# Earlier loads, a full-width coordinates' product, and two orders swapped in five turns of an attention loop

## The chip, the cores and the metric

The kernel runs on one core of a Trainium2 chip. The metric is the device time of one execution in microseconds; the number quoted is the median of three runs. Engines are named as the profile names them: PE (TensorE matmuls), PEld (its weight loads), DVE (VectorE), ACT (ScalarE), POOL (GpSimd), SP (SyncE, which here only issues loads and stores).

## The reference

A small vision tower over 32 images of 49 tokens, 128 channels, all in float32:

```python
patches = images cut in 16x16 patches                  # (32, 49, 768)
x = patches @ W_patch + b_patch + pos_embed            # (32, 49, 128)
coords, spinor = x @ W_coord + b, x @ W_spinor + b     # 8 and 4 columns
x = (coords @ W_embed + b) * sum(spinor**2) + x
h = (layernorm(x) * gamma + beta) @ W_out + b_out
h = h + attention(layernorm(h))                        # 8 heads of 16, band of 0.1 added to the scores
h = h + experts(layernorm(h))                          # 2 shared, 64 routed, top 6
```

`attention` is softmax(q k / 4 + band) v per image and head, with row maxima taken off ahead of the exponentials.

## The kernel before

Channels lie on the 128 partitions, tokens along the free dimension. The 1568 tokens are four chunks of 392 (8 images). The order of the work on each engine is written out by hand, and the engines keep step by semaphores alone.

**Front.** SP issues all loads in one queue: the first third of the patch weights (`wpatch`, k-tiles 0 and 1 of 6), the same k-tiles of the patches of chunk 0 (`pat`), a wait until the first of these has landed (L287, `sp.wait_ge(s_wpatch, 16)`), then the rest of both, two small pieces of `weights`, the patches of chunk 1, a small embedding matrix, and 256 KB of constants (`cst`: identity, centring and mean matrices). After a wait for the last patches of chunk 0 come those of chunk 2, after a wait for those of chunk 1 those of chunk 3, and then the remaining weights and constants. `pat` is 1176 KB a chunk.

PE runs the patch product of a chunk (`patch_product`, L379, 6 k-tiles of 128x128 weights by 392 columns; each float32 matmul appears as two records). Between chunks it fits the stages of earlier chunks in a wavefront (`START`): `spinors_coordinates` (L409, one product with 40 columns of weights: 4 spinor columns, a gap, and 8 coordinate columns from 32 on), `manifold` (L417 and L418, weights of 8 and 4 rows), `centre` (L423), `variance` (L430), and later `tokenizer_out` (L434, L435) and `queries_keys` (L441, L442). A small transpose that folds two matrices (`fold_first`, L395, it needs `cst`) runs just ahead of the patch product of chunk 2. ACT, DVE and POOL take each stage's output.

**Turns.** Attention goes over 16 pairs of images. In turn n the engines do, each in its own order:

- PE: `scores(n)` (L458 band, L460), `weigh_values(n-3)` (L480), `transpose_probs(n-2)` (L469), then `project_v(n-1)` (L451), with other stages in between in later turns (`project_out`, L500, first at the end of turn 6; in turn 5 also `folded_value_bias`, L389).
- DVE: `sums(n-1)` (row sums of the exponentials, L1044, and their reciprocals, L1046), then `shift(n)` (row maxima, L1035, then scores less maxima, L1039).
- ACT: `take_oT(n-3)` (L824), `take_probsT(n-2)` (L802), `exponentials(n)` (L808), `take_v(n-1)` (two masked copies of the value rows, L816), and in turns 3 to 6 a copy of expert weights behind them.
- POOL: `fetch(n+1)` (keys by head, L1230), `normalise(n-1)` (L1238), and in turns 4 to 7 a split of expert weights (L1246 or L1250).

`take_v(n-1)` waits for `project_v(n-1)`, and since the value rows have one bank of PSUM, `project_v(n)` waits for `take_v(n-1)`. `scores(n)` waits for `fetch(n)` and for `shift(n-2)`. From turn 7 on the router of finished chunks is woven in. After the turns the experts run in a loop of 33 pairs to the end.

Of the kernel before, what the change touches and what calls it, by code (L numbers as in the profile page):

```python
# [29 lines left out]
P = 128  # L30
# [4 lines left out]
KT = CHANNELS * PATCH * PATCH // P  # L35
DC, DS = 8, 4
HEADS, HD = 8, 16
# [8 lines left out]
CW = CI * SEQ  # L46
PW = 2 * SEQ
PAIRS = IMAGES // 2
# [8 lines left out]
W_SPINCO, W_OUT, W_Q, W_K, W_V, W_O, W_ROUTER, W_EMBED = 0, 40, 168, 296, 424, 552, 1064, 1128  # L57
V0 = W_EMBED + 128
CO_AT = 32
# [5 lines left out]
C_IDENT, C_CENTER, C_MEAN, C_ONES, C_BANDQ = 0, 128, 256, 384, 512  # L65
# [5 lines left out]
def build(nc, patches, w_patch, weights, consts, experts, gate_scratch, out):  # L71
    ctx = ExitStack()
    with ctx:
        def sb(name, shape, dt=F32):
            return ctx.enter_context(nc.sbuf_tensor(name, shape, dt))

        def sem(name):
            return ctx.enter_context(nc.semaphore(name))
# [4 lines left out]
        cst = sb("cst", [P, CCOLS])  # L83
# [3 lines left out]
        x0, xenh = qbuf[:, :, 0, :], qbuf[:, :, 1, :]  # L87
# [68 lines left out]
        bA, bB = (bank[2], bank[1], bank[5], bank[0]), (bank[3], bank[4], bank[6], bank[7])  # L156

        b_v, b_s, b_pT, b_o = bank[1], bank[2:4], bank[4], bank[5:7]
# [7 lines left out]
        s_wpatch, s_weights, s_consts = sem("wpatch_in"), sem("weights_in"), sem("consts_in")  # L166
# [10 lines left out]
        cs_mm, spinco_ready = sem("cs_mm"), sem("spinco_ready")  # L177
# [42 lines left out]
        def w(a, n, rows=P):  # L220
            return wts[0:rows, a:a + n]

        def c_(a, n, rows=P):
            return cst[0:rows, a:a + n]
# [55 lines left out]
        @block.sync  # L280
        def _(sp):
            def load_patches(c, k, arrived):
                sp.dma_start(pat[:, k, chunk[c]], patches[:, k, chunk[c]]).then_inc(arrived, 16)

            sp.dma_start(wpatch[:, 0:2, :], w_patch[:, 0:2, :]).then_inc(s_wpatch, 16)
            load_patches(0, slice(0, 2), s_pat[0])
            sp.wait_ge(s_wpatch, 16)  # L287
            sp.dma_start(wpatch[:, 2:KT, :], w_patch[:, 2:KT, :]).then_inc(s_wpatch_rest, 16)
            load_patches(0, slice(2, 4), s_pat_rest[0])
            load_patches(0, slice(4, KT), s_pat_rest[1])  # L290

            sp.dma_start(wts[:, 0:W_Q], weights[:, 0:W_Q]).then_inc(s_weights, 16)
            sp.dma_start(wts[:, V0:WCOLS], weights[:, V0:WCOLS]).then_inc(s_weights, 16)
            load_patches(1, slice(0, KT), s_pat[1])
            sp.dma_start(wembed[CO_AT:CO_AT + DC, :], weights[0:DC, W_EMBED:V_COORD + 1]).then_inc(s_embed, 16)
            sp.dma_start(cst[:, 0:C_BANDQ], consts[:, 0:C_BANDQ]).then_inc(s_consts, 16)

            sp.wait_ge(s_pat_rest[1], 16)
            load_patches(2, slice(0, KT), s_pat[2])
            sp.wait_ge(s_pat[1], 16)  # L300
            load_patches(3, slice(0, KT), s_pat[3])
            sp.dma_start(wts[:, W_Q:V0], weights[:, W_Q:V0]).then_inc(s_weights_rest, 16)
            sp.dma_start(cst[:, C_BANDQ:CCOLS], consts[:, C_BANDQ:CCOLS]).then_inc(s_consts_rest, 16)

            sp.wait_ge(wo_blank, 1)
            for h in range(HP):
                for m in range(2):
                    at = (2 * h + m) * HD
                    sp.dma_start(wo[at:at + HD, m, :], weights[h * HD:(h + 1) * HD, W_O:W_O + 2 * P]).then_inc(s_wo, 16)
            for s in range(2):  # L310
                sp.dma_start(wraw[:, s, :], experts[s]).then_inc(s_wraw[s], 16)

            def load_gates(j, s):

                for e in range(2):
                    sp.dma_start(gbc[e * FF:(e + 1) * FF, s, :],
                                 bcast(gate_scratch[bass.ds(2 * j + e, 1), :].rearrange("a n -> (a n)"), 0, FF)).then_inc(s_gbc[s], 16)

            def refill_weights(p, s):

                sp.wait_ge(wgu_low, p - 1)
                sp.wait_ge(wd_low, p - 1)
                sp.dma_start(wraw[:, s, :], experts[bass.ds(p, 1), :, :].rearrange("a p n -> p (a n)")).then_inc(s_wraw[s], 16)

            def refill_gates(j, s):

                sp.wait_ge(hid_ready, CH * (j - GS + 2))
                load_gates(j, s)

            refill_weights(2, 0)  # L330
            refill_weights(3, 1)


            def store_gates(c):
                sp.wait_ge(gateT_ready, c + 1)
                sp.dma_start(gate_scratch[:, chunk[c]], gateT[:, c, :]).then_inc(gate_stored[c], 16)

            def load_first_gates(c):
                sp.wait_ge(gate_stored[c], 16)
                for j in range(c // 2, 2):  # L340
                    for e in range(2):
                        sp.dma_start(gbc[e * FF:(e + 1) * FF, j, chunk[c]],
                                     bcast(gate_scratch[2 * j + e, chunk[c]], 0, FF)).then_inc(s_gfirst[c], 16)

            for c in range(CH):
                store_gates(c)
                load_first_gates(c)
            for j in range(2, GS):
                load_gates(j, j)
            with sp.Fori(0, XP // GS - 1) as r:  # L350
                for v in range(GS):
                    refill_weights(GS * r + (GS + v), v % 2)
                    refill_gates(GS * r + (GS + v), v)
            refill_weights(XP, 0)
            for c in range(CH):
                sp.wait_ge(result_ready, c + 1)
                sp.dma_start(out[:, chunk[c]], result[:, c, :]).then_inc(s_out, 16)
            sp.wait_ge(s_out, 16 * CH)
# [3 lines left out]
        def _(pe):  # L362
# [3 lines left out]
            pe.wait_ge(s_wpatch, 16)  # L366

            def patch_product(c):
                if c == 2:
                    fold_first()  # L370
                pe.wait_ge(s_pat[c], 16)
                if c == 3:
                    pe.wait_ge(fold_ready, 2)
                for k in range(KT):
                    if c == 0 and k == 2:
                        pe.wait_ge(s_wpatch_rest, 16)
                    if c == 0 and k in (2, 4):
                        pe.wait_ge(s_pat_rest[k // 2 - 1], 16)
                    last = pe.matmul(bA[c][:, 0:CW], wpatch[:, k, :], pat[:, k, chunk[c]], start=(k == 0), stop=(k == KT - 1))  # L379
                last.then_inc(x0_mm, 1)  # L380

# [10 lines left out]
            def fold_first():  # L392

                pe.wait_ge(s_consts, 16)
                pe.transpose(bA[3][:, P:2 * P], w(W_OUT, P), c_(C_IDENT, P)).then_inc(woutT_mm, 1)  # L395
# [7 lines left out]
            def spinors_coordinates(c):  # L403
                if c == 0:
                    folded_beta()
                if c == 1:
                    fold_second()
                pe.wait_ge(x0_ready, c + 1)
                pe.matmul(bB[c][0:CO_AT + DC, 0:CW], w(W_SPINCO, CO_AT + DC), x0[:, c, :], start=True, stop=True).then_inc(cs_mm, 1)  # L409

            def manifold(c):

# [314 lines left out]
        def _(act):  # L727
# [103 lines left out]
                    take_probsT(n - 2, n % 2)  # L831

            def end(n):
                if n < PAIRS:
                    exponentials(n, n % 2)
                if 1 <= n <= PAIRS:
                    take_v(n - 1, (n - 1) % 2)

            def attend(n):
                begin(n)  # L840
                end(n)
# [128 lines left out]
        def _(dve):  # L970
# [58 lines left out]
                      lambda c: norm(1, c, xn[:, chunk[c]]), take_k)  # L1029


            def shift(j, s):
                dve.wait_ge(scores_mm, j + 1)
                sc = b_s[s][0:PW, 0:CW].rearrange("p (a b) -> p a b", a=HEADS)
                dve.tensor_reduce(smax[:, s, :], sc, AX_X, ALU.max).then_inc(smax_ready, 1)  # L1035
                dve.wait_ge(smax_ready, j + 1)
                if j >= 2:
                    dve.wait_ge(probs_ready, j - 1)
                dve.tensor_tensor(sshift[:, s, :].rearrange("p (a b) -> p a b", a=HEADS), sc, bcast(smax[:, s, :], 2, SEQ),  # L1039
                                  ALU.subtract).then_inc(sshift_ready, 1)  # L1040
# [9 lines left out]
                dve.scalar_tensor_tensor(h2[:, chunk[c]], b_out[c][:, 0:CW], bproj[:, :], h1[:, chunk[c]], ALU.add, ALU.add).then_inc(h2_ready, 1)  # L1050

            def begin(n):
                if 1 <= n <= PAIRS:
                    sums(n - 1, (n - 1) % 2)

            def end(n):
                if n < PAIRS:
                    shift(n, n % 2)
                if n == 5:
                    dve.wait_ge(biasmm_ready, 2)  # L1060
                    dve.tensor_tensor(bproj[:, :], b_out[0][:, 0:1], w(V_BO, 1), ALU.add).then_inc(bias_ready, 1)
# [358 lines left out]
```

## Time and profile before

| | |
|---|---|
| median of 3 runs | 344.21 us (344.13 to 344.43) |
| the profiled execution | 344.38 us, span 342.6 us |
| PE busy | 329.4 us (96%) |
| POOL, DVE, ACT busy | 259.0, 227.4, 210.4 us |
| front (loads, tokenizer, queries and keys) | 0 to 51 us |
| turns of attention | 51 to 112 us |

Matmuls are pipelined: a busy PE is not one at its peak, and the start to start distance of two matmuls is the time that one takes from the next. Every start in a row of the timeline is in microseconds from the span's beginning.

### The profile page before, as it was taken

How to read it: one execution, taken by the hardware profiler on the slowest of the kernel's cores; microseconds unless marked ns; L12 is line 12 of the kernel's file. 1: busy time of each engine (PE TensorE's matmuls, PEld its weight loads, DVE VectorE, ACT ScalarE, POOL GpSimd, SP SyncE). 2: the span in 40 equal slices, each digit the busy share in tenths (PEclk: the TensorE clock that was granted, in tenths of full speed). 3: DMA queues.
4: the chain of work that ended last, by engine and by line, in shares of the span. 5: the costliest groups of instructions: out<-in, count | busy, mean ns of one | idle time of the engine just before them, and what ended most of it. 6: DMA issues, size and time to landing. Idle time of an engine off the chain costs nothing.

```text
span 342.6 us, 7162 instructions
## 1 busy us (share of the span) xinstructions
PE 329.4 (96%) x1967; PEld 280.6 (82%) x1967; DVE 227.4 (66%) x467; ACT 210.4 (61%) x491; POOL 259.0 (76%) x271
## 2 busy tenths in 40 slices
PE   7999998999999999999999999999999999999994
PEld 3553446777887878999999999999999999999993
DVE  0134898768786896676666767667676676766765
ACT  1126886766676666566576665756666566675662
POOL 1000446776666776999999999999999999999992
PEclk9999999999999999999999999999999999999997
DMA  7960000000002217966655765655666666566102
GB/s 233 369 213 2 0 1 1 23 27 3 0 3 61 60 37 175 236 163 164 170 134 141 164 161 121 178 156 129 151 174 142 142 168 153 128 166 165 36 0 94
DMA packets 15872, 39.77 MB, mean 116 GB/s; under 512 B 2280, under 2 KB 11504, under 8 KB 15856
## 3 DMA queue, kind: packets, MB, share of 16 engines
q1 hardware_dynamic: 15856, 39.58, 44.3%
q8 instruction: 8, 0.13, 0.1%
q14 instruction: 8, 0.07, 0.1%
HBM read 38.36 MB, written 1.20 MB: 115 GB/s over the span
## 4 chain that ended last, share of the span: by engine, by line
PE 75%; DVE 7%; POOL 5%; ACT 5%; issue 3%; DMA 3%; SPq 1%; DVEq 0%; POOLq 0%; ACTq 0%
PE bank L609 19%; PE bank L600 13%; PE bank L602 12%; PE bank L601 12%; PE bank L379 4%; POOL hid L1291 3%; PE bank L460 2%; DMA pat<-patches 2%; PE bank L500 2%; PE bank L469 1%; PE bank L480 1%; PE bank L451 1%; DVE prod L1122 1%; PE bank L570 1%; PE bank L417 1%
## 5 line engine op out<-in xcount | busy, mean ns | idle before, releaser
L1291 POOL TENSOR_TENSOR hid<-prod,pat 128x392 f32<-128x392 f32 x128 | 144.5, 1148 | 13.7 <-DVE prod L1122 11.6
L1128 DVE TENSOR_TENSOR hidl<-hid,hidh 128x392 fp32r<-128x392 f32 x132 | 85.7, 650 | 65.2 <-ACT hidh L891 34.0
L891 ACT ACTIVATE hidh<-hid 128x392 fp32r<-128x392 f32 x132 | 69.8, 529 | 68.1 <-POOL hid L1291 67.9
L600 PE MATMUL bank<-x2h,wh 128*128 128x392 f32 x264 | 93.2, 353 | 0.0
L602 PE MATMUL bank<-x2h,wl 128*128 128x392 f32 x264 | 90.1, 341 | 0.0
L601 PE MATMUL bank<-x2l,wh 128*128 128x392 f32 x264 | 89.9, 341 | 0.0
L1122 DVE TENSOR_TENSOR prod<-bank,act_g 128x392 f32<-128x392 f32 x132 | 73.9, 560 | 2.3 <-ACT act_g L885 2.0
L885 ACT ACTIVATE act_g<-bank 128x392 f32<-128x392 f32 x132 | 64.6, 490 | 8.2 <-PE bank L602 7.1
L600 PEld LDWEIGHTS bank<-x2h,wh 128*128 128x128 f32 x264 | 49.5, 188 | 4.8 <-issue 0.7
L601 PEld LDWEIGHTS bank<-x2l,wh 128*128 128x128 f32 x264 | 49.8, 189 | 0.0
L609 PE MATMUL bank<-hidh,wh 128*128 128x392 f32 x132 | 47.8, 362 | 1.9 <-DVE hidl L1128 1.5
L602 PEld LDWEIGHTS bank<-x2h,wl 128*128 128x128 f32 x264 | 49.5, 188 | 0.0
L609 PE MATMUL bank<-hidl,wh 128*128 128x392 f32 x132 | 45.3, 343 | 0.0
L609 PE MATMUL bank<-hidh,wl 128*128 128x392 f32 x132 | 45.3, 343 | 0.0
L1216 POOL TENSOR_TENSOR sq<-rstd 128x392 f32<-128x392 f32 x8 | 7.0, 869 | 41.6 <-ACT rstd L759 41.6
L1246 POOL TENSOR_TENSOR wl<-wraw,wh 128x256 fp32r<-128x256 f32 x33 | 32.1, 972 | 1.0
L609 PEld LDWEIGHTS bank<-hidh,wh 128*128 128x128 f32 x132 | 24.8, 188 | 8.1 <-DVE hidl L1128 3.1
L609 PEld LDWEIGHTS bank<-hidh,wl 128*128 128x128 f32 x132 | 25.1, 190 | 0.0
L1250 POOL TENSOR_TENSOR wl<-wraw,wh 128x128 fp32r<-128x128 f32 x33 | 25.0, 758 | 0.0
L609 PEld LDWEIGHTS bank<-hidl,wh 128*128 128x128 f32 x132 | 25.0, 189 | 0.0
L1238 POOL TENSOR_TENSOR probs<-probs,rsum 98x392 f32<-98x392 f32 x16 | 14.0, 878 | 9.8 <-DVE rsum L1046 8.4
L379 PE MATMUL bank<-pat,wpatch 128*128 128x392 f32 x48 | 17.9, 521 | 1.2 <-DMA pat<-patches 1.1
(145 smaller groups left out, 414.6 us busy)
## 6 DMA issues: line engine op xcount, KB each, us to landing
pat<-gate_scratch SPq DMA_DIRECT2D x60, 392.0 KB, 5.2
wraw<-experts SPq DMA_DIRECT2D x33, 192.0 KB, 2.4
pat<-patches SPq DMA_DIRECT2D x3, 1176.0 KB, 7.1
pat<-patches SPq DMA_DIRECT2D x3, 392.0 KB, 4.8
pat<-gate_scratch SPq DMA_DIRECT2D x12, 98.0 KB, 2.8
out<-xman SPq DMA_DIRECT2D x4, 196.0 KB, 1.9
wts<-weights SPq DMA_DIRECT2D x1, 544.0 KB, 8.1
gate_scratch<-pat SPq DMA_DIRECT2D x4, 98.0 KB, 2.1
```

The costliest lines, as they stand in the source:

```text
L379: last = pe.matmul(bA[c][:, 0:CW], wpatch[:, k, :], pat[:, k, chunk[c]], start=(k == 0), stop=(k == KT - 1))
L600: pe.matmul(b[:, 0:CW], wh[:, hs, a:a + P], x2h[:, c, :], start=True, stop=False)
L601: pe.matmul(b[:, 0:CW], wh[:, hs, a:a + P], x2l[:, c, :], start=False, stop=False)
L602: last = pe.matmul(b[:, 0:CW], wl[:, hs, a:a + P], x2h[:, c, :], start=False, stop=True)
L609: last = pe.matmul(b_sum[c][:, 0:CW], x[:, hs, a:a + P], y[:, slot, :], start=False, stop=True, skip_group_check=True)
L885: act.activation(act_g[:, s, :], b_gu[banks][0][:, 0:CW], ACT.Silu).then_inc(actg_ready, 1)
L891: act.activation(hidh[:, slot, :], hid[:, s, :], ACT.Copy).then_inc(hidh_ready, 1)
L1122: dve.tensor_tensor(prod[:, s, :], b_gu[banks][1][:, 0:CW], act_g[:, s, :], ALU.mult).then_inc(prod_ready, 1)
L1128: dve.tensor_tensor(hidl[:, slot, :], hid[:, s, :], hidh[:, slot, :].bitcast(F32), ALU.subtract).then_inc(hidl_ready, 1)
L1246: pool.tensor_tensor(wl[:, hs, 0:2 * P], wraw[:, hs, 0:2 * P], wh[:, hs, 0:2 * P].bitcast(F32), ALU.subtract).then_inc(wgu_low, 1)
L1250: pool.tensor_tensor(wl[:, hs, 2 * P:], wraw[:, hs, 2 * P:], wh[:, hs, 2 * P:].bitcast(F32), ALU.subtract).then_inc(wd_low, 1)
L1291: pool.tensor_tensor(hid[:, s, :], prod[:, s, :], gate, ALU.mult).then_inc(hid_ready, 1)
```

## The change

Three edits in three places:

1. SP no longer waits for the first weights ahead of the rest of the loads, and the load of `cst` moves from ahead of the patches of chunk 2 to behind them. To go with it, `fold_first` (which needs `cst`) moves from ahead of the patch product of chunk 2 to its middle.
2. The product for spinors and coordinates is 128 columns of weights wide in place of 40. Its other 88 columns are a part of the neighbouring matrix; nobody reads what they give.
3. In turns 2 to 6 DVE takes the maxima of turn n ahead of the sums of turn n-1, and ACT copies the value rows of turn n-1 ahead of the exponentials of turn n.

```diff
             load_patches(0, slice(0, 2), s_pat[0])
-            sp.wait_ge(s_wpatch, 16)
             sp.dma_start(wpatch[:, 2:KT, :], w_patch[:, 2:KT, :]).then_inc(s_wpatch_rest, 16)
...
-            sp.dma_start(cst[:, 0:C_BANDQ], consts[:, 0:C_BANDQ]).then_inc(s_consts, 16)
 
             sp.wait_ge(s_pat_rest[1], 16)
             load_patches(2, slice(0, KT), s_pat[2])
+            sp.dma_start(cst[:, 0:C_BANDQ], consts[:, 0:C_BANDQ]).then_inc(s_consts, 16)
...
             def patch_product(c):
-                if c == 2:
-                    fold_first()
...
+                    if c == 2 and k == KT // 2:
+                        fold_first()
...
-                pe.matmul(bB[c][0:CO_AT + DC, 0:CW], w(W_SPINCO, CO_AT + DC), x0[:, c, :], start=True, stop=True).then_inc(cs_mm, 1)
+                pe.matmul(bB[c][:, 0:CW], w(W_SPINCO, P), x0[:, c, :], start=True, stop=True).then_inc(cs_mm, 1)
...
             def end(n):
+                if 2 <= n < 7:
+                    take_v(n - 1, (n - 1) % 2)
                 if n < PAIRS:
                     exponentials(n, n % 2)
-                if 1 <= n <= PAIRS:
+                if n == 1 or 7 <= n <= PAIRS:
                     take_v(n - 1, (n - 1) % 2)
...
-            def shift(j, s):
+            def maximum(j, s):
                 dve.wait_ge(scores_mm, j + 1)
                 sc = b_s[s][0:PW, 0:CW].rearrange("p (a b) -> p a b", a=HEADS)
                 dve.tensor_reduce(smax[:, s, :], sc, AX_X, ALU.max).then_inc(smax_ready, 1)
+
+            def shift(j, s):
+                sc = b_s[s][0:PW, 0:CW].rearrange("p (a b) -> p a b", a=HEADS)
                 dve.wait_ge(smax_ready, j + 1)
...
             def begin(n):
+                if 2 <= n < 7:
+                    maximum(n, n % 2)
                 if 1 <= n <= PAIRS:
                     sums(n - 1, (n - 1) % 2)
 
             def end(n):
                 if n < PAIRS:
+                    if not 2 <= n < 7:
+                        maximum(n, n % 2)
                     shift(n, n % 2)
```

## Rows read from the trace of the kernel before

**Rows 1.** The page, the chain that ended last, by engine.

```profile
PE 75%; DVE 7%; POOL 5%; ACT 5%; issue 3%; DMA 3%; SPq 1%; DVEq 0%; POOLq 0%; ACTq 0%
```

**Rows 2.** SP's waits in the first 40 us: total, times, longest (us).

```profile
SPq L288 <- DMA wpatch<-w_patch: 1.2, 1, 1.2
```

**Rows 3.** Stretches of the front: engines busy, PEclk, DMA share, GB/s (last column).

```profile
4.00:5.00 1.00, 0.83 (x4) 0.61 (x3) 0.00 (x0) 0.00 (x0) 0.00 (x0) 1.00 0.71 167
6.00:7.00 1.00, 1.00 (x3) 0.34 (x1) 0.00 (x0) 0.00 (x0) 0.00 (x0) 1.00 1.05 387
```

**Rows 4.** Timeline of PE and PEld, first 17 us: start, duration, line, [idle before].

```profile
4.75 2.49 PE L379 MATMUL bank<-pat,wpatch 128*128 128x392 f32 x4 [0.17 <-DMA pat<-patches]
8.20 2.87 PE L379 MATMUL bank<-pat,wpatch 128*128 128x392 f32 x8 [0.95 <-DMA pat<-patches]
12.76 3.59 PEld L379 LDWEIGHTS bank<-pat,wpatch 128*128 128x128 f32 x12 [0.80 <-DMA pat<-patches]
16.81 0.27 PE L395 MATMUL bank<-cst,wts 128*128 128x128 f32 x1
```

**Rows 5.** Timeline of PE, 28 to 33 us: products of neighbouring stages.

```profile
28.73 0.93 PE L423 MATMUL bank<-qbuf,cst 128*128 128x392 f32 x2
29.59 0.85 PE L409 MATMUL bank<-qbuf,wts 128*40 128x392 f32 x2
31.23 0.93 PE L423 MATMUL bank<-qbuf,cst 128*128 128x392 f32 x2
31.99 0.82 PE L430 MATMUL bank<-sq,cst 128*128 128x392 f32 x2
```

**Rows 6.** By tile, weight loads of 40 and 128 columns: ns min/median/max, first and last.

```profile
L409 PEld LDWEIGHTS bank<-qbuf,wts x8: 113/114/116, 11.8 to 29.6; 128*40 128x40 f32 x8
L423 PEld LDWEIGHTS bank<-qbuf,cst x8: 186/188/189, 28.7 to 35.9; 128*128 128x128 f32 x8
```

**Rows 7.** The chain that ended last, turn 2: start, us, what.

```profile
57.93 0.53 DVE smax L1035
58.47 0.58 DVE sshift L1039
59.07 0.53 ACT probs L808
```

**Rows 8.** Timeline of all engines around turn 3.

```profile
57.96 0.42 PE L458 MATMUL bank<-bandk,bandq 98*98 98x392 f32 x1
58.09 0.84 POOL L1238 TENSOR_TENSOR probs<-probs,rsum 98x392 f32<-98x392 f32 x1 [0.78 <-DVE rsum L1046]
58.89 0.86 POOL L1230 TENSOR_TENSOR khead<-xman,cst 128x392 f32<-128x392 f32 x1
58.98 0.38 PE L480 MATMUL bank<-probsT,vimg 98*32 98x49 f32 x16
59.29 0.54 PE L469 MATMUL bank<-cst,probs 98*98 98x98 f32 x4
59.51 0.61 ACT L816 ACTIVATE vimg<-bank,cst 98x128 f32<-98x128 f32 x2
59.64 0.56 DVE L1044 TENSOR_REDUCE ssum<-probs 98x8 f32<-98x392 f32 x1 [0.60 <-ACT probs L808]
60.17 0.46 PE L451 MATMUL bank<-wts,xn 128*98 128x128 f32 x2 [0.34 <-ACT vimg L816]
```

**Rows 9.** Timeline of PE in a later turn, where L451 waits for nothing.

```profile
77.14 0.54 PE L469 MATMUL bank<-cst,probs 98*98 98x98 f32 x4
77.52 0.38 PE L451 MATMUL bank<-wts,xn 128*98 128x128 f32 x2
```

**Rows 10.** Timeline, extra work of turns 4 to 6 and the first output projection.

```profile
63.74 0.50 PE L389 MATMUL bank<-wts 128*128 128x1 f32 x4
63.75 0.73 POOL L1246 TENSOR_TENSOR wl<-wraw,wh 128x256 fp32r<-128x256 f32 x1
67.91 1.59 PE L500 MATMUL bank<-oT,wo 128*128 128x196 f32 x8
```

## The prediction

> **What bounds the kernel now.** I read the page's chain first: PE holds three quarters of it [rows 1]. Each of the three edits therefore counts only where PE, in the front or in turns 2 to 6, waits for something else or spends more than it must. From the turns on, everything hangs on semaphores of earlier work; no transfer comes at a fixed time. So a front or a turn that ends earlier by some amount should carry that amount to the end, if PE's start of the next stretch moves by it.
>
> Then the waits and the stretches of the first microseconds. SP stands 1.2 us before it issues the third load [rows 2]; between 4 and 5 us the loads move 167 GB/s, two microseconds later 387 [rows 3]. PE waits for patches three times: ahead of the first products, 0.95 us ahead of k-tile 2 of chunk 0, and until 12.76 for chunk 1 [rows 4].
>
> Then the chain in the turns. From 57 to 67 us it repeats one cycle, 2.43 us a turn, on DVE and ACT: sums and reciprocal 0.72 us, maxima 0.54, shift 0.60, exponentials 0.57, and sums again [rows 7, 8]. The reader should see that the maxima need only the scores, which PE finished long before, yet stand behind the sums. PE waits in the same turns for the value copies (L451) [rows 8].
>
> **The loads.** Removing SP's wait brings all later issues forward by 1.2 us, but the rate of transfer, not the issue, sets when chunk 1 lands. What is gained is the hole in the stream: (387 - 167) / 387 = 0.57 us in that one microsecond. The bounds are 0 (the first patches land later because others now stand close behind them, and give it back) and 1.2 (the issue counts in full). I take 0.6. For chunk 0 the gain is the smaller one, since PE must still finish its first four matmuls at 7.24, 0.95 us ahead of the wait's end; it needs the rest only to keep ahead of chunk 1. The first ten matmuls run at twice the distance of later ones: 2.49 us for four against 2.87 for eight [rows 4], 1.2 GHz against 2.4, though the clock column reads 1.00. One of the eight may now fall into the slow part, 0.33 us; between PE's end of chunk 0 and 12.76 there is some 0.3 us of room for it (its 40-column product, at 11.8, is the only work between).
>
> `cst` behind the patches of chunk 2 lets these land 262 KB / 387 GB/s = 0.68 us earlier. PE reaches them at 16.2 in place of 16.8, so this removes a wait that the first edit would have made; worth 0 by itself. `cst` itself is then complete by about 16.1 (the same bytes as before the first products of chunk 2, 0.6 earlier), and the moved transpose asks for it six matmuls into chunk 2, near 18.2: 2 us of cover. If that cover were gone PE would wait with its product half done, and chunk 2 and all behind it would be late by the difference. The transpose itself (at most 0.27 us, [rows 4]) costs the same in either place. DVE copies its result before `fold_second` at about 20: 1.5 us of cover. SP has one issue more ahead of its wait for chunk 1, which lands three microseconds later; nothing there.
>
> **The wide product.** Four products of 40 columns become four of 128. From a 128-wide product to the 40-wide one the pair ahead takes 0.86 us (28.73 to 29.59); between two 128-wide ones it takes 0.76 (31.23 to 31.99) [rows 5]. So each product on PE's path gives 0.10 us. Chunk 0's hides behind the load of chunk 1; three remain: 0.3 us. The Trainium skill, "TensorEngine Tiling (Array Packing)", section "Tiling Modes", Key Properties, says that changing the tiling mode drains the engine; the 0.10 is what such a drain would look like here. Against the change speaks the weight load: 114 ns for 40 columns, 188 for 128 [rows 6]. Not hidden, its 74 ns twice for three products would cost 0.44 us and leave the edit at -0.14; in rows 5 the 188-ns loads of L430 fit in the 0.33 us a matmul takes, so I count them as hidden. Bounds: 0.14 lost, 0.4 gained. The Trainium skill, "TensorE: Matmul & The Clock Gate", section "Step-by-step: what each phase is for", has the weight load grow with the column count, which is what would make the product slower if nothing ran beside it; the load rows agree with it in direction. The moving columns stay 392, ACT reads the same rows, and the bank is written full width with nobody else in it.
>
> **The turns.** Without the maxima in the cycle, DVE and ACT could turn in 2.43 - 0.54 = 1.89 us. Other queues then bind. PE's own work in a turn: scores 1.02 (57.96 to 58.98), weighing 0.31, transposes 0.38 (77.14 to 77.52), values 0.22 = 1.93 [rows 8, 9]. POOL's: 0.80 (58.09 to 58.89) + 0.81 = 1.61, and 0.7 or 0.4 more in turns 4 to 6 [rows 8, 10]. The new ACT order puts the copies (0.5 us to the next start) ahead of the exponentials, and these copies wait for PE's value product, which stands behind the transposes of n-2, which wait for POOL. That cycle spans two turns: sums 0.57, reciprocal and its hand-over 0.88, POOL 0.84, transposes 0.57 to ACT's copy of them, 0.47, values 0.5 = 3.85, or 1.92 a turn. So it does not bind above PE.
>
> I wrote out starts with these distances, each engine in its order:
>
> - Turn 2: PE as before (its value product at 57.75 waits for a copy in the old order). Values copied 58.26, exponentials 58.76 in place of 59.07.
> - Turn 3: scores at 57.96 as before; maxima 59.09, which now push the sums from 59.33 to 59.63; value product 59.67 in place of 60.17; exponentials 60.95.
> - Turn 4: scores 59.88; POOL normalises until 61.35, transposes 61.41, values 61.79; exponentials 62.95.
> - Turn 5: scores wait for POOL's keys, 62.22; L389 adds 0.44; values 64.27; exponentials 65.43.
> - Turn 6: POOL's split delays the keys, scores 64.81; values 66.52; the projection L500 follows at 66.74 in place of 67.91. Exponentials 67.80, where five turns of 2.43 gave 68.79.
>
> PE enters turn 7 earlier by 1.17 us, ACT and DVE by 0.99, POOL by 0.4. POOL idles in turn 8 and catches up. In turn 7 the residual's sum on DVE ends at 69.65 and PE wants it at 69.79, so PE's 1.17 just survives. Sum for the turns: 1.17. Bounds: 0.3 (turn 2's gain alone is passed on, because the longer ACT queue and POOL's splits take the rest) and 1.4.
>
> **Sum.** 0.6 + 0.3 + 1.17 = 2.07 us off 344.38, the profiled execution (span 342.6 and 1.8 around it), that is 342.3; it stood 0.17 above the median, so the median goes to 342.2 (rounded).
>
> **Rivals.**
>
> - *The copies hold the exponentials.* If the value product is ready later than I wrote (POOL's splits, maxima in front of the sums), the cycle over two turns grows. At 2.25 us a turn the turns give 0.18 x 5 = 0.9 less what turn 2 keeps, about 0.5: 343.0 to 342.8. For it: two margins were under 0.15 us. Against: PE's wait for the copies, 0.34 to 0.5 a turn, goes in any case.
> - *The loads give nothing.* Others close behind the first patches delay these: 0.3 + 1.17 = 1.5, so 342.7. For it: chunk 0's remaining patches arrive late against the bytes moved (PE waits until 8.20 with the stream full since 5); against: chunk 1 is bound by bytes.
> - *PE's clock rises later.* Before, PE was busy nearly throughout from 1.23 to 7.24 and was fast from 8.20. If the first patches land 0.6 us later the idle stretch ahead of them grows, and all twelve matmuls of chunk 0 may run slow: it ends 2.1 us later, chunk 1 begins at 14.6, 1.85 late, against 1.5 gained: 344.6. With six slow matmuls of chunk 1 also, 2.0 more: 346.5. It decides once more than one matmul of chunk 1 is slow.
> - *The wide product costs*: its loads not hidden, 0.44 less than forecast: 342.6.
>
> **How the numbers follow.** Chances: forecast with small variants 0.53, the wide product that costs 0.05, the copies 0.13, the loads 0.12, the clock 0.08 (most of it slower), and 0.09 that several small losses leave less than can be told from no change. About 0.2% (0.7 us) is what a measurement of this kernel can tell. Faster 0.80, same 0.12, slower 0.08. Range 341.5 to 343.7: the low end takes 1.2 for the loads and 1.4 for the turns, the high end a loss at the front beside a gain of 0.5 in the turns.
>
> **What would show it.** Loads: the hole between 4 and 5 us filled; chunk 1's products begin near 12.2. Product: 0.76 in place of 0.86 ahead of L409. Together L441's first product some 0.9 earlier. Turns: PE no longer waits for the value copies in turns 3 to 6, exponentials 1.9 to 2.4 us apart, and the first L500 follows the first scores 1.2 us sooner than before. Wrong: PE's first products slow beyond 8.2, a wait for `cst` inside chunk 2, or exponentials that wait for the copies and still come 2.4 apart.

## The result and the profile after

Over 20 executions of each, the changed kernel takes 342.99 us in the median (341.15 to 345.54), the kernel before 344.96 (343.58 to 351.23). The ratio is 0.995, 95% interval 0.9926 to 0.9974: faster by 1.7 us, between 0.9 and 2.6. The ratio leaves out four executions of the kernel before, of over 349 us, in which it ran in a slower state; the other 16 have a median of 344.62. The forecast was 342.2, range 341.5 to 343.7, from a kernel shown at 344.21 in three executions; over 20 that kernel stands 0.75 higher, and the changed one 0.8 above the forecast. The two profiled executions stand at 344.38 and 342.24 (spans 342.6 and 340.4), so 2.1 to 2.2 us apart, against 2.07 in the sum.

**The loads.** SP's wait of [rows 2] has gone from its list. A stretch of the changed kernel, columns as in [rows 3]:

```profile
4.00:5.00 1.00, 0.66 (x4) 0.52 (x3) 0.00 (x0) 0.00 (x0) 0.00 (x0) 1.00 1.05 360
```

The hole between 4 and 5 us is filled, 360 GB/s in place of 167. PE's timeline, which answers to [rows 4]:

```profile
4.80 1.55 PE L378 MATMUL bank<-pat,wpatch 128*128 128x392 f32 x4 [0.34 <-DMA pat<-patches]
7.38 2.87 PE L378 MATMUL bank<-pat,wpatch 128*128 128x392 f32 x8 [1.03 <-DMA pat<-patches]
12.07 6.19 PE L378 MATMUL bank<-pat,wpatch 128*128 128x392 f32 x18 [0.16 <-DMA pat<-patches]
```

The products of the first patches begin 0.05 us later, those of the rest of chunk 0 0.82 us earlier, chunk 1's first product begins at 12.07 in place of 12.76, and the moved transpose waits for nothing (it begins at 18.10, 0.11 us ahead of the next product, as it did in its old place).

**The product.** The same stages as in [rows 5, 6]:

```profile
27.91 0.93 PE L422 MATMUL bank<-qbuf,cst 128*128 128x392 f32 x2
28.67 0.82 PE L408 MATMUL bank<-qbuf,wts 128*128 128x392 f32 x2
```
```profile
L408 PEld LDWEIGHTS bank<-qbuf,wts x8: 186/190/192, 11.0 to 28.7; 128*128 128x128 f32 x8
```

From L422 to L408 it takes 0.76 us in place of 0.86, though each weight load takes 190 ns in place of 114. PE's weight loads, the kernel before and the changed one, show what the 0.10 us are:

```profile
29.59 0.15 PEld L409 LDWEIGHTS bank<-qbuf,wts 128*40 128x40 f32 x2 [0.56 <-issue]
```
```profile
28.34 0.52 PEld L408 LDWEIGHTS bank<-qbuf,wts 128*128 128x128 f32 x2
```

Before, the first load of the narrow product began at 29.59, with its product: PE had finished nothing of it during the matmul ahead. The wide one begins at 28.34, 0.33 us ahead of its product, while that matmul runs. The scores of turn 0 begin at 50.63, before 51.59: the front gives 0.96 us, 0.69 of it ahead of chunk 1 and 0.27 behind.

**The turns.** PE's waits and starts, to be held against [rows 8, 10] with the front's 0.96 us taken off:

```profile
58.71 0.39 PE L450 MATMUL bank<-wts,xn 128*98 128x128 f32 x2
58.99 0.39 PE L457 MATMUL bank<-bandk,bandq 98*98 98x392 f32 x1
63.83 0.42 PE L457 MATMUL bank<-bandk,bandq 98*98 98x392 f32 x1 [0.21 <-POOL khead L1238]
65.76 1.49 PE L499 MATMUL bank<-oT,wo 128*128 128x196 f32 x8
66.95 0.48 PE L457 MATMUL bank<-bandk,bandq 98*98 98x392 f32 x1
```

No value product of turns 3 to 6 waits for the copies any more, and the first projection starts 2.15 us earlier, 1.19 of it made in the turns. The chain of waits shows who took over, POOL, its normalising and the keys behind it:

```profile
59.48 0.84 POOL probs L1246
60.32 0.81 POOL khead L1238
...
62.97 0.82 POOL khead L1238
```

From the scores of turn 7 (66.95 after 69.20) to the experts every start of PE that I compared is 2.23 to 2.26 us earlier. Nothing is given back or added later.

### The profile page after: what moved, and what is told of

Same layout as the page of the kernel before. It is cut to its first block, busy times and chain, and to the rows that moved or that the text cites. A ratio compares the mean times of both kernels' runs of the same rounds, so it can differ in the third digit from the quotient of the medians.

```text
span 340.4 us, 7162 instructions
## 1 busy us (share of the span) xinstructions
PE 327.5 (96%) x1967; PEld 280.6 (82%) x1967; DVE 227.0 (67%) x467; ACT 210.7 (62%) x491; POOL 258.5 (76%) x271
## 4 chain that ended last, share of the span: by engine, by line
PE 74%; POOL 8%; DVE 6%; issue 4%; ACT 4%; DMA 2%; SPq 1%; POOLq 0%; DVEq 0%; ACTq 0%
PE bank L608 19%; PE bank L599 13%; PE bank L601 12%; PE bank L600 12%; PE bank L378 4%; POOL hid L1299 3%; DMA pat<-patches 2%; PE bank L459 2%; PE bank L499 2%; POOL khead L1238 1%; PE bank L468 1%; POOL probs L1246 1%; PE bank L479 1%; DVE prod L1130 1%; PE bank L569 1%
## 5 line engine op out<-in xcount | busy, mean ns | idle before, releaser
L378 PE MATMUL bank<-pat,wpatch 128*128 128x392 f32 x48 | 16.9, 500 | 1.5 <-DMA pat<-patches 1.5
```

## The experiments

The totals of single executions scatter over four microseconds (the last section shows one reason), so I judge by distances in the profile: chunk 1's first product to tell the loads; from there to the scores of turn 0 (38.83 us before, 38.56 after) for the product; from the scores of turn 0 to those of turn 7 (17.61 before, 16.32 after) for the turns. The distance from chunk 1 to the scores of turn 0 holds one load, the patches of chunk 2, which come late in some executions (below).

**Each edit alone.** The loads:

```diff
-            sp.wait_ge(s_wpatch, 16)
...
(the constants behind the patches of chunk 2, the fold in its middle)
```

> The kernel before with the loads' edit alone (no wait of SP ahead of the third load, the constants behind the patches of chunk 2, the fold in the middle of chunk 2). Theory, the three edits add up: chunk 1's first product begins at 12.07 in place of 12.76, everything behind it is 0.69 us earlier, scores of turn 0 at 50.90 (before 51.59), those of turn 7 at 68.51 (before 69.20). Rival, the loads' gain needs the shorter turns or is taken back in the wavefront: scores of turn 0 at 51.3 or later. Rival, the fold in the middle waits for constants: more than 0.4 us between two products of chunk 2.

Measured: chunk 1 at 11.86, scores of turn 0 at 50.69, of turn 7 at 68.30; the two distances are 38.83 and 17.61, as before. Ratio 0.9979 (0.9935 to 1.0024). The loads' gain passes through whole in the profile; in the total a single edit of this size can't be told from no change.

```diff
-                pe.matmul(bB[c][0:CO_AT + DC, 0:CW], w(W_SPINCO, CO_AT + DC), x0[:, c, :], ...
+                pe.matmul(bB[c][:, 0:CW], w(W_SPINCO, P), x0[:, c, :], ...
```

> The kernel before with the 128-column product alone. Theory: nothing for chunk 0, which waits for patches, then some 0.09 us for each of three products: scores of turn 0 at 51.32 (before 51.59), turn 7 at 68.93. Rival, weight loads that are not hidden: scores of turn 0 at 51.9. Rival, no effect without the earlier loads: 51.59.

Measured: from chunk 1 to the scores of turn 0 38.57 us, 0.26 less. But these scores came at 50.61, since chunk 1 began at 12.04, with SP's wait in place. That start was not the product's doing (ratio 1.0011, 0.9982 to 1.004): the loads land at another time in each execution, and one execution says little of them.

```diff
             def begin(n):
+                if 2 <= n < 7:
+                    maximum(n, n % 2)
...
             def end(n):
+                if 2 <= n < 7:
+                    take_v(n - 1, (n - 1) % 2)
...
(both orders as in the change, nothing else)
```

> The kernel before with the new orders in turns 2 to 6 alone. Theory: the front as before (scores of turn 0 at 51.59) and the scores of turn 7 at 67.91, 1.29 us earlier than 69.20. Rival, a part of the turns' gain came from the front, for instance PE arriving in another phase against POOL: 68.2 or later.

Measured: 51.98 and 68.30, a distance of 16.32. Ratio 0.9953 (0.9916 to 0.999). The distance matches; the absolute starts are 0.39 us late, because chunk 1 and chunk 2 waited for patches in this execution. 1.29 us belong to the turns, whatever the front does.

**One order of the turns alone.** DVE's first (all of the last hunks but those of `take_v`):

```diff
+                if 2 <= n < 7:
+                    maximum(n, n % 2)
                 if 1 <= n <= PAIRS:
                     sums(n - 1, (n - 1) % 2)
...
```

> The kernel before with DVE's new order alone (maxima of turns 2 to 6 ahead of the sums); ACT copies the value rows behind the exponentials as before. Theory, the maxima are what the cycle was made of: scores of turn 7 at 68.0 to 68.3, most of the 1.29 us. Rival, the value copies bind once the maxima are gone, so that one order is worth little without the other: scores of turn 7 at 68.8 or later, and PE still waits 0.3 us and more a turn for the copies.

Measured: 52.23 to 68.56, that is 16.33 us, the whole gain. Ratio 0.9944 (0.9904 to 0.9984). My range for it was too careful by 0.1 to 0.4 us, and the rival falls. With the maxima gone from the cycle the exponentials come early enough for copies that stand behind them: of the value products of turns 3 to 6 only that of turn 4 is late, by 0.2 us. Then ACT's alone:

```diff
+                if 2 <= n < 7:
+                    take_v(n - 1, (n - 1) % 2)
                 if n < PAIRS:
                     exponentials(n, n % 2)
...
```

> The kernel before with ACT's new order alone (value copies of turns 2 to 6 ahead of the exponentials). Distance from the scores of turn 0 to the scores of turn 7: 17.61 us before, 16.33 with the maxima's order alone, 16.32 with both. Theory, DVE's cycle alone sets the turn and the copies' order is free either way: 17.61, at most 0.1 less. Rival, each order gives a part of the gain: 17.0 or less. Rival, the copies put the exponentials later: over 17.7.

Measured: 51.32 to 68.41, 17.09 us: 0.52 less, so my theory missed, and the rival of a share for each order (17.0 or less) missed by 0.1. DVE's cycle did stay (exponentials at 58.80, 61.23 and so on, 2.43 apart), and PE got to the scores of turn 6 no sooner, since it now waited for POOL's keys:

```profile
65.07 0.42 PE L458 MATMUL bank<-bandk,bandq 98*98 98x392 f32 x1 [0.68 <-POOL khead L1232]
...
67.11 1.59 PE L500 MATMUL bank<-oT,wo 128*128 128x196 f32 x8
```

In both kernels the scores of turn 6 stand 13.75 us behind those of turn 0; the 0.52 us come between there and the projection, where the value product had waited for copies (67.46 in the kernel before, 0.79 us behind the transposes; 0.38 here). That wait, and not the cycle, is what the new ACT order removes; the new DVE order removes it too. The two gains overlap: 1.28 and 0.52 make 1.29.

**The width.** Columns of weights in the changed kernel:

```diff
-                pe.matmul(bB[c][:, 0:CW], w(W_SPINCO, P), ...
+                pe.matmul(bB[c][0:96, 0:CW], w(W_SPINCO, 96), ...
```

and the same with 64.

> The changed kernel with 96 columns of weights in the coordinates' product in place of 128. Theory, a change of the array's shape costs the 0.10 us: 96 columns count as the full width, so L422 to L408 stays at 0.76 us (28.67 less 27.91), as with 128. Rival, the price goes with the columns: something between 0.76 and 0.86.

> The changed kernel with 64 columns of weights in the coordinates' product. Theory of the array's shape: 0.86 us from L422 to L408, as with 40 columns, and the scores of turn 0 some 0.26 us later against chunk 1's first product than with 128 (38.83 in place of 38.56). Rival, columns count one by one: 0.83 or less.

96 columns:

```profile
28.18 0.93 PE L422 MATMUL bank<-qbuf,cst 128*128 128x392 f32 x2
28.95 0.82 PE L408 MATMUL bank<-qbuf,wts 128*96 128x392 f32 x2
```

64 columns:

```profile
28.59 0.93 PE L422 MATMUL bank<-qbuf,cst 128*128 128x392 f32 x2
29.45 0.87 PE L408 MATMUL bank<-qbuf,wts 128*64 128x392 f32 x2
```

0.77 and 0.86 us, and from the second coordinates' product to the scores of turn 0 30.05 and 30.35 (30.08 with 128, 30.29 with 40). From chunk 1's product the distances are 38.53 and 39.12; the latter misses my 38.83 by 0.29, of which 0.23 lies ahead of that second product, since chunk 2's patches were late (the first eighteen records of chunks 1 and 2 took 6.42 us in place of 6.19). The price is a step between 64 and 96 columns, not a slope: with 96 the first weight load begins at 28.62, 0.33 us ahead of its product, with 64 at 29.45, with it. It fits a change of the array's shape, and 96 columns would have done.

**The loads' parts.** SP's wait removed, the constants left in their old place:

> The kernel before with SP's wait removed and nothing else: the constants stay ahead of the patches of chunk 2. Theory: chunk 1 begins by 12.4 as in the changed kernel (11.8 to 12.4 in five looks; 12.0 to 13.2 in five looks with the wait), but chunk 2's patches land 0.7 us later than in the changed kernel, so PE waits ahead of chunk 2: 4.3 to 4.8 us from chunk 1's first product to chunk 2's in place of 4.16. Rival: the patches of chunk 2 are in time either way and the constants' place is free: 4.16.

```profile
11.89 4.22 PE L378 MATMUL bank<-pat,wpatch 128*128 128x392 f32 x12
16.05 4.12 PE L378 MATMUL bank<-pat,wpatch 128*128 128x392 f32 x12
```

4.16 us: the rival holds, chunk 2's patches were in time with the constants ahead of them. Of the six executions with the old place, two show chunk 2 late, by 0.08 and 0.23 us; of the eight with the new one, three do (the one with 64 columns, and the first and third of "Past the change"), by 0.22, 0.36 and 0.14. So no gain of the constants' place shows. Chunk 1's start in all profiled executions with PE's six matmul records ahead of the patches: with SP's wait 12.76, 12.04, 12.83, 13.23, 12.50 (mean 12.67); without it 12.07, 11.86, 12.38, 12.35, 11.75, 12.79, 11.85, 11.89 (mean 12.12). So 0.55 us for the wait, with 0.4 to either side in one execution. The two groups overlap, and by their scatter I estimate the 0.55 as uncertain by about as much again: it excludes little more than no gain and twice the gain.

**The clock at the start.** The changed kernel without the six matmul records that PE does ahead of the patches:

```diff
-            for n in (CW, CW, 2 * SEQ):
-                pe.matmul(bB[3][:, 0:n], half[:, 0:P], half[:, 0:n], start=True, stop=True)
```

> The changed kernel without the six matmul records of PE ahead of the first patches. It prices the rival of a clock that rises later. Theory: the first products of chunk 0 all run at twice the distance (0.65 us in place of 0.33), chunk 0 ends at 12 to 13 us in place of 10.3 and chunk 1 begins at 13 to 14.5 in place of 12.1; the scores of turn 0 come 1 to 2.4 us later. Rival: loads cover it, since the rest of chunk 0's patches is late anyway: chunk 1 still begins by 12.5.

```profile
5.20 5.67 PE L376 MATMUL bank<-pat,wpatch 128*128 128x392 f32 x12 [5.20 <-DMA pat<-patches]
...
11.61 0.93 PE L406 MATMUL bank<-qbuf,wts 128*128 128x392 f32 x2 [0.62 <-DVE qbuf L989]
12.37 6.09 PE L376 MATMUL bank<-pat,wpatch 128*128 128x392 f32 x18
```

Twelve at full rate take 4.22 us (the row of chunk 1 in the run before); here they took 5.67, 1.45 more at 0.33 each, so four or five ran slow, not twelve. My theory missed: its condition, twelve slow records, did not come about. Chunk 1 began at 12.37, as the rival said, but not because the loads covered the late clock. It began 0.76 us behind the coordinates' product, the distance of two wide products without a wait: its patches were there, and PE was the late one. The same holds in the run with the keys a turn earlier, below, where chunk 0's twelve records took 6.15 us (six slow) and chunk 1 began at 12.79, again 0.76 behind. So a late clock does move chunk 1, by some tenths of a microsecond with four to six slow records. The price of the rival for twelve was never put to the test. (Its total of 346.4 us comes from a clock that fell elsewhere, below.)

**Past the change.** Three attempts to take what POOL now holds; together they also show that POOL is the next bound. Value copies first in turn 1 too:

```diff
-                if 2 <= n < 7:
+                if 1 <= n < 7:
                     take_v(n - 1, (n - 1) % 2)
...
```

> The changed kernel with the value copies ahead of the exponentials in turn 1 too. In the changed kernel PE waits 0.64 us in turn 2 for the copies of turn 1. Theory: this wait goes, scores of turn 3 come 0.6 to 0.8 us earlier against those of turn 0 (6.37 before, 5.6 to 5.8 now), then DVE's sums and POOL hold the transposes, and 0.2 to 0.35 is left at the scores of turn 7 (16.32 to 16.0 or 16.1). Rival: the sums and POOL take all of it back, 16.3. Rival: all of it stays, 15.7.

Measured: scores 2 to 3 take 2.49 us in place of 2.93, scores 3 to 4 2.44 in place of 1.99, the whole 16.33. The first rival: all taken back. PE waits for POOL's keys, 0.58 us, ahead of the scores of turn 6. Ratio 0.9958 (0.9907 to 1.001). Then the keys a turn earlier:

```diff
-            TURNS += [("fetch", n + 1), ("begin", n)] + MID.get(n, []) + [("end", n), ("normalise", n - 1)] + ...
+            TURNS += [("begin", n)] + MID.get(n, []) + [("end", n), ("fetch", n + 2), ("normalise", n - 1)] + ...
...
(and ("fetch", 3) ahead of the loop)
```

> The changed kernel with POOL's keys by head one turn earlier: each turn does fetch(n+2) ahead of normalise(n-1), where before fetch(n+1) stood behind normalise(n-2). In the changed kernel POOL idles ahead of the normalising and PE then waits for keys ahead of the scores of turns 4, 5 and 6, some 0.5 us in sum. Theory, POOL's order is what keeps the shorter turns above PE's 1.92 us: scores of turn 0 to turn 7 fall from 16.32 to 15.8 to 16.0. Rival, the next wait behind it (transposes for the normalised rows) takes it: 16.2 or more. Rival, the keys now in front delay the normalising: over 16.4.

Measured: 15.75 us, a little more gain than the theory had; but at the first gate products (from the scores of turn 0 to ACT's second activation of them) only 0.27 of the 0.57 us is left. It goes between the scores of turns 11 and 12 (4.19 us in place of 3.92, and 4.20 in the next run, which has the same order of POOL); which wait takes it stays open. Ratio 0.9968 (0.9931 to 1.0005).

Both edits together:

> As the run before, and the value copies ahead of the exponentials in turn 1 too, which alone moved nothing because PE then waited for keys in turn 4 (2.44 us from scores 3 to scores 4 in place of 1.99). Theory, with the keys there in time its 0.44 us at turn 3 stays in part: 15.4 to 15.7 from the scores of turn 0 to those of turn 7, and a total 0.5 to 0.9 us under the changed kernel's. Rival, DVE's sums and POOL's normalising bind in turn 3 or 4 and take it back: as the run before, 15.8 to 16.0.

Measured: 15.38 us to the scores of turn 7, 0.94 less than the changed kernel, and 1.00 less at the same gate products. 343.06 us median (340.06 to 344.79), ratio to the kernel before 0.9935 (0.9905 to 0.9966). Its fastest execution is 1.1 us under the changed kernel's fastest, its median no lower; the two intervals overlap, so in total time it is not shown to be faster than the changed kernel, and the 0.5 to 0.9 us that I expected there did not show. In the profile it is 1.00 us ahead up to the first gate products, and against the kernel before it is faster.

## Why the prediction was right, and where not

- *PE's path decides, and a gain ahead of it passes through.* Shown: 2.23 to 2.26 us at every start of PE from the scores of turn 7 to the experts.
- *The loads, 0.6.* 0.69 in the profiled pair, 0.55 in the means. The bytes missing from one microsecond (0.57) fit better than the issue's 1.2 us, but chunk 1's start scatters by 0.4 us, so that the pair came within 0.1 of the forecast is partly luck. One step failed: I wrote that chunk 0's gain is the smaller one and needed only to keep ahead. It was the larger, 0.82, and chunk 1 could have gained only some 0.2 us without it: before, PE began the coordinates' product of chunk 0 at 11.80 and could have begun chunk 1 0.78 us behind it (29.59 to 30.37 is that distance), at 12.58, 0.18 ahead of 12.76. So the path over the rest of chunk 0, its product and its coordinates' product bound nearly as much as chunk 1's bytes. And no record of the eight fell into the slow part, since in this execution the clock rose earlier than before.
- *The constants' place.* I wrote that it removes a wait which the first edit would have made. It did not show: 4.16 us to chunk 2 without it, and chunk 2 late in three of eight executions with it. That step failed; it cost the sum nothing, as it stood there with 0. The transpose's cover was as forecast (18.10 against 18.2).
- *The product, 0.3.* 0.26 to 0.27, and by a change of shape: 64 columns pay it, 96 do not. The Trainium skill's "Changing tiling mode (not just tile) drains the TensorE" ("TensorEngine Tiling (Array Packing)", Key Properties) agrees with the 0.10 us at the border that [rows 5] show. The sum was right, the three equal parts of 0.10 were not. For chunks 2 and 3 the gain is 0.12 and 0.13 us, 0.09 and 0.10 ahead of the product and 0.03 behind it, and the longer weight loads are hidden. For chunk 1 it is 0.03 at most: there the product follows a matmul of one column (L401 in the kernel before, L400 in the changed one), it gains 0.07 ahead (0.14 us in place of 0.21 from that stage) and loses 0.04 or 0.05 behind (20.55 to 21.38, in place of 21.30 to 22.09). The longer load is not hidden there.
- *The turns, 1.17.* 1.29 at the scores of turn 7, 1.19 at the projection ahead of them; the rest is the projection itself, 1.49 us in place of the 1.59 that it took when it had to wait. Less the front, the list of starts was within 0.15 us everywhere (scores 58.92, 61.26, 63.85 forecast; 58.99, 61.18, 63.83 found). What I had not seen is that one of the two orders was enough. I worked out only their sum, and counted PE's wait for the copies as something that the ACT order must remove. It was an echo of the late exponentials. Two slips in the working change nothing: the cycle over two turns adds up to 3.83, not 3.85, and the low end of the range, by the terms named for it, to 341.3, not 341.5.
- *The rivals.* Copies that hold the exponentials: no, the cycle over two turns stayed under PE's and POOL's. Loads that give nothing: no in the pair, and not likely by the means. The clock at the start: the idle time ahead of the first patches grew from 0.17 to 0.34 us, but the first four records took 1.55 us in place of 2.49, so the reason that I gave for it did not hold; its price for twelve slow records is untested, as no execution had more than six. Not on my list: a fall of PE's clock between the last router work and the first experts, which makes the total uncertain and may account for 1.7 us in the ratio where the profiles show 2.2: the changed kernel's 12 executions with a mean granted clock of 0.992 or more have a median of 341.97, 17 such of the kernel before in a later series 344.06, which is 2.1 us. That comparison goes over two series and was chosen after the fact, so it is a hint and not a proof.

## What to carry to other kernels

Where a reduction on a cycle needs only what another engine finished long ago, put it ahead of the operation that closes the cycle, and then walk every other queue: here this gave the starts to 0.15 us and named POOL as the next bound. When two reorderings meet in one cycle, work out each alone too; a wait on the first engine can be the echo of the second. And judge sub-percent changes by distances between landmarks, with no transfer between them where that can be had, and not by totals alone.

## What the runs showed of the hardware

PE's clock can fall to 1.2 GHz in the middle of a busy kernel. The run with the maxima alone, and below it the changed kernel; the column ahead of the DMA share is the granted clock, 1.00 for 2.4 GHz and 0.50 for 1.2:

```profile
115.00:120.00 5.00, 5.00 (x18) 4.31 (x19) 3.16 (x17) 1.64 (x4) 2.46 (x4) 0.50 0.22 53
```
```profile
115.00:120.00 5.00, 4.41 (x31) 3.48 (x31) 4.96 (x14) 3.46 (x6) 3.43 (x4) 1.00 0.05 13
```

From DVE's second to its third product of the experts (L1122, 114.27 and 120.82 in the kernel before) it takes 6.55 or 6.56 us where the clock stays, 10.18 or 10.19 in four of the fourteen profiles, and 7.98 in one. From 105 to 110 us, ahead of the fall, PE was busy 4.75 of 5 us in both of these runs. Low mean clocks (0.982 to 0.990 over the execution) are found in executions of the kernel before as well, in 12 of 60 over three series, against 8 of 20 of the changed kernel; whether shorter turns make it more frequent is open, and nothing here was tried against it. At the start the first matmuls run at half rate while the column of the granted clock reads 1.00. The column shows 1.00 there because the trace has no clock record yet: its first one, at full clock, begins at 6.65 us before and at 4.20 after, which agrees with the first four products' 2.49 and 1.55 us. The moment of the rise differs from execution to execution, from 4.20 to 9.10 us in thirteen profiles that have PE's six matmul records ahead of the patches; it is 8.20 in the one that does not. What it depends on is open.

A weight load overlaps the matmul ahead of it where both weights have 96 or 128 columns: it begins 0.33 us ahead of its own product. Behind a full-width matmul, loads of 40 and 64 columns begin only with their product, and cost 0.10 us.
